# Two leading tiles instead of three pick five features by one-hot matmuls in a recommender kernel

## The edit

LEAD goes from 3 to 2. Tiles 0 and 1 still read the five features EXTRA by one-hot matmuls. Tile 2 now gathers 31 features, as later tiles do; its conversion of the extra indices, its eight builds of OHX on VectorE, its 40 one-hot matmuls on TensorE and ScalarE's copy of their result are gone, and its second split part has 15 features instead of 10. The buffer of the extra indices holds two tiles instead of three.

```diff
-EXTRA, LEAD = (23, 24, 30, 34, 35), 3
+EXTRA, LEAD = (23, 24, 30, 34, 35), 2
```

## What the kernel has to compute

```python
e = jnp.stack([tbl_0[ids[:, 0]], ..., tbl_38[ids[:, 38]]], axis=1)   # (2048, 39, 16)
for W in (W0, W1):                                                  # h starts as x0 = e
    Wr = W[:, :, 0].reshape(Hout, x0.shape[1], Hk)
    h = jnp.einsum('bfd,bqd,hfq->bhd', x0, h, Wr)
    outs.append(h)
z = jnp.sum(jnp.concatenate(outs, axis=1), axis=2)                  # (2048, 256)
h = jnp.concatenate([z, dense_ctx], axis=1)
h = jnp.maximum(h @ W_top1 + b_top1, 0.0)
h = jnp.maximum(h @ W_top2 + b_top2, 0.0)
y = h @ W_top3
```

## Baseline

| | whole span | 48 to 91 us (tile 0) | 91 to 137 us (tile 1) | 137 to 183 us (tile 2) |
|---|---|---|---|---|
| TensorE busy, us | 807.8 (93%) | 34.06 | 41.48 | 45.65 |
| VectorE busy, us | 597.2 (69%) | 31.07 | 38.37 | 34.70 |
| ScalarE busy, us | 525.8 (60%) | 20.30 | 29.71 | 29.95 |
| GpSimd busy, us | 559.6 (64%) | 33.86 | 36.86 | 36.26 |
| granted TensorE clock | 0.996 | 0.92 | 1.00 | 1.00 |

### Its profile

The page is one execution under the profiler, slowest core; times in us unless marked ns, Lnnn a source line. Parts: engine busy times, 40 slices in busy tenths (PEclk is TensorE's granted clock), DMA queues, the critical chain, the costliest instruction groups (busy, mean ns, idle before and its releaser), DMA issues.

```text
span 870.5 us, 15687 instructions
## 1 busy us (share of the span) xinstructions
PE 807.8 (93%) x5830; PEld 652.0 (75%) x5830; DVE 597.2 (69%) x947; ACT 525.8 (60%) x1061; POOL 559.6 (64%) x485
## 2 busy tenths in 40 slices
PE   0377899999999999999999999999999999999998
PEld 0344568787878888787878787878788887878885
DVE  3877885858686877767686858586868777583221
ACT  2444565757566675758474757576666757574634
POOL 5777787877878787878787877878787850000000
PEclk9999999999999999999999999999999999999999
DMA  8141012121211111111111121212121101000000
GB/s 246 35 148 47 5 28 40 22 47 19 50 14 38 26 31 33 32 36 28 39 29 39 24 45 21 47 17 51 15 47 17 31 8 50 15 22 15 20 1 0
DMA packets 36986, 32.17 MB, mean 37 GB/s; under 512 B 16955, under 2 KB 33611, under 8 KB 36654
## 3 DMA queue, kind: packets, MB, share of 16 engines
q1 hardware_dynamic: 21114, 24.86, 9.7%
q0 software_dynamic: 15392, 3.97, 6.1%
q10 hardware_dynamic: 404, 2.34, 0.9%
HBM read 20.61 MB, written 0.01 MB: 24 GB/s over the span
## 4 chain that ended last, share of the span: by engine, by line
PE 70%; DVE 7%; POOL 6%; SPq 5%; issue 4%; ACT 4%; DMA 3%; ACTq 0%
PE side_b L883 14%; PE acc L830 8%; PE acc L832 8%; PE acc L831 8%; PE ring L811 7%; POOL X L390 6%; SPq L334 5%; DVE ZL L619 3%; PE side_a L877 2%; DMA XB<-X 2%; DVE OH L647 2%; PE side_c L846 2%; PE side_b L877 2%; PE side_c L838 2%; PE side_b L879 2%
## 5 line engine op out<-in xcount | busy, mean ns | idle before, releaser
L390 POOL DMA_INDIRECT X<-tbl,idx x481 | 559.4, 1163 | 152.1 <-issue 146.3
L405 ACT ACTIVATE Z<-ring 128x512 f32<-128x512 f32 (+1 forms) x416 | 248.9, 600 | 105.8 <-PE ring L803 57.6
L611 DVE CAST ZH<-Z 128x1024 fp32r<-128x1024 f32 x192 | 134.2, 699 | 152.9 <-ACT Z L405 151.1
L619 DVE TENSOR_TENSOR ZL<-Z,ZH 128x1024 fp32r<-128x1024 f32 x192 | 233.8, 1218 | 1.8
L830 PE MATMUL acc<-ZH,W0H 128*128 128x512 f32 x384 | 222.3, 579 | 10.1 <-DVE ZL L619 10.0
L883 PEld LDWEIGHTS side_b<-G,W 128*128 128x128 f32 x1248 | 153.5, 192 | 7.4 <-ACT G L465 0.2
L811 PE MATMUL ring<-XT,SEL 117*128 117x512 bf16 x384 | 155.4, 407 | 0.8 <-ACT Z L405 0.8
L883 PE MATMUL side_b<-G,W 128*128 128x128 f32 x1248 | 154.2, 275 | 0.0
L832 PE MATMUL acc<-ZH,W0L 128*128 128x512 f32 x384 | 152.3, 396 | 0.0
L831 PE MATMUL acc<-ZL,W0H 128*128 128x512 f32 x384 | 151.5, 395 | 0.0
L830 PEld LDWEIGHTS acc<-ZH,W0H 128*128 128x128 f32 x384 | 76.1, 198 | 22.5 <-DVE ZL L619 20.3
(11 more groups left out here) (127 smaller groups left out, 1056.1 us busy)
## 6 DMA issues: line engine op xcount, KB each, us to landing
XB<-X SPq DMA_DIRECT2D x512, 20.0 KB
idxb<-sids SPq DMA_DIRECT2D x16, 512.0 KB, 4.0
X<-tbl,idx POOLq DMA_INDIRECT x481, 5.1
W<-w1t SPq DMA_DIRECT2D x1, 2496.0 KB, 9.0
G<-w ACTq DMA_DIRECT2D x1, 1472.0 KB, 15.6
idxb_extra<-xids SPq DMA_DIRECT2D x1, 960.0 KB, 20.8
G<-sel SPq DMA_DIRECT2D x1, 526.5 KB
WT2S<-wt SPq DMA_DIRECT2D x1, 512.0 KB, 8.6
```

The lines of the kernel that those rows point to most:

```text
L390: nc.gpsimd.indirect_dma_start(out=X[:, t % 2, f * D:(f + 1) * D], out_offset=None, in_=tables[f], in_offset=bass.IndirectOffsetOnAxis(ap= ...
L405: A(Z[0:rows, zslots(g).start + k, :], ring[u % BANKS][0:rows, :], ACT.Square).then_inc(z_done, 1)
L611: nc.vector.tensor_copy(ZH[:, slots(g), :], Z[:, zslots(g), :]).then_inc(zh_done, 1)
L619: TT(ZL[:, slots(g), :], Z[:, zslots(g), :], ZH[:, slots(g), :].bitcast(F32), ALU.subtract).then_inc(zl_done, 1)
```

## Measured

Change in run time: +0.26%.

The changed kernel takes 875.33 us (median; 873.81 to 877.12) against 873.26 us for the kernel before (870.95 to 874.80). The ratio is 1.0026, with a 95% interval of 1.0019 to 1.0034: 2.1 us slower by the medians.

What follows compares the result with a forecast made beforehand. The prediction took TensorE and GpSimd to be close to the limit through the first half. It summed 873.4 + 2.2 (late stage) + 0.3 (wider splits) + 1 (clock) = 876.9 us, range 874.2 to 879.4.

Steps and rivals of the forecast that it cites:

- The main cause: Third tile's split: it starts only when the last gather has landed; five more gathers exceed its 3.3 us of slack.
- The date: Third tile's last gather: data at about 124.7 us, 3.9 us after ScalarE came, with 1 us given back for faster gathers.
- What is caught up behind the wait: Third tile's stage: TensorE's early matmuls, 1.2 us of removed matmuls and 1.75 us less ScalarE idling leave 2.2 us late.
- the wider splits: Split of the third tile, now with more gathered features: claimed to add 0.3 us.
- The clock: TensorE after the stall of 4 us or more: a lower granted clock, counted as about 1 us.
- Later tiles: Tiles after the third: they keep slack, the fourth landed 6 us early; the end follows TensorE, so nothing is won back.
- The other side: Third tile: faster gathers land near 122 us, ScalarE hardly waits, about 872.5 us; within 0.2% 22%, faster by over 0.2% 5%.

## Looking back

### Why the prediction was right, and where its terms were off

The prediction said 876.9 us, 3.5 us slower, with a range of 874.2 to 879.4; measured were 875.33 us and 2.1 us slower.

**The main cause was named rightly and is shown.** A tile's split (ScalarE and VectorE part the gathered values into three bf16 parts) cannot start until the tile's last gather has landed, and five more gathers push that date for the third tile past the moment at which ScalarE comes for the data. In the changed kernel ScalarE idles 5.76 us there; before, it did not wait, and the split starts at 126.71 instead of 120.81. The five gathers added to the unchanged kernel made the same wait (5.79 us) and took it from 873.20 to 877.11 us; two gathers instead of five made no wait and no difference (ratio 1.0004); five gathers spread over five tiles with room for them cost nothing that shows (ratio 1.0000, 0.9987 to 1.0014). Against it stands what is removed: the one-hot taken out without the gathers made the kernel 4.8 us faster (868.43 against 873.20).

The two do not simply add up: 3.9 - 4.8 would be 0.9 us faster, and the change is 2.1 us slower (the ratios are 1.0050 and 0.9949, each known to 0.0016 or better, and 1.0026). The traces show what gets lost, between markers: VectorE's first cast (L609) of a tile's layer one marks its start, and the third tile is made ready in the second one's layer one, tile 1. ScalarE ends the square (L405) ahead of the split 27.52 us after that marker in the kernel before, and 25.83 us after it with the one-hot taken out and no gathers added. In the changed kernel it is ready just as early, after 25.83 us, and with VectorE's eight builds put back after 27.55. But this gain of 1.7 us is lost in the wait: the split starts 31.58 us after the marker, when the data have landed and not when ScalarE comes. What is saved behind the split is kept.

**The date.** The prediction put the data at 124.7 us, 3.9 us after ScalarE had come for them, and had taken off 1 us because gathers would run faster without VectorE's one-hot builds beside them. The split started 5.9 us later than before. Of that, 1.3 us is the start of this run (the last gather of tile 1 began at 77.29 instead of 76.00). Without that the data came 4.6 us late, and 0.7 us was missing. The 1 us was wrong: from the last gather of tile 1 to the 31st of tile 2 (31 gathers on) 47.45 us passed before and 47.19 after, 0.26 less, and the five profiled kernels that keep the builds and have no gather added in between, the one before among them, took from 47.16 to 47.77 us. The long gathers that the prediction laid to the builds stand beside another instruction: one of 1.79 us at 108.50 in the trace of before starts inside VectorE's subtraction (L619) of 108.27 to 109.48, and one of 1.80 us stands at 108.58 after, without any build (the last section).

**What is caught up behind the wait.** Of the 3.9 us by which the data were to come late, 2.2 were to be left at the end of the stage; the rest, 1.7 us, was to be caught up for three reasons: TensorE does the one-hot matmuls that come next while ScalarE waits, the 40 matmuls that go save 1.2 us, and ScalarE's idling for them (1.75 us before 124.05) disappears. From the start of the split to the next tile's marker 17.99 us passed before and 16.42 after: 1.57 us, so the size holds. The reasons are seen when the stretch is parted where TensorE begins to turn the split values (L838). The rows are, in this order, those of before, after, the one-hot taken out without the gathers, and the five gathers with all of the one-hot kept (L842 there):

```profile
129.90 0.63 PE L838 MATMUL side_c<-IDB,X 128*117 128x128 bf16 x8 [1.24 <-DVE X L631]
134.19 0.63 PE L838 MATMUL side_c<-IDB,X 128*117 128x128 bf16 x8 [1.49 <-DVE X L631]
127.23 0.63 PE L838 MATMUL side_c<-IDB,X 128*117 128x128 bf16 x8 [1.40 <-DVE X L631]
135.83 1.08 PE L842 MATMUL side_c<-IDB,X 128*117 128x128 bf16 x8 [1.98 <-DVE X L635]
```

| | split to turn, us | turn to marker, us |
|---|---|---|
| before | 9.09 | 8.90 |
| after | 7.48 | 8.94 |
| one-hot taken out, no gathers, no wait | 7.81 | 8.92 |
| five gathers waited for, one-hot kept | 7.18 | 10.47 |

With all of the one-hot kept, the wait alone shortens the first part by 1.91 us: TensorE does these matmuls during the wait, and their result is there when ScalarE comes for it. Without a wait, their removal alone shortens it by 1.28 us. So the reasons were right, but they are two ways to much the same gain, not a sum: together, with the wider splits in it, they give 1.61 us.

**The clock.** This is the term that was mis-sized: about 1 us was counted for the clock that TensorE loses after the stall. It does lose it: the mean granted clock is 0.88 from 120 to 132 us and 0.98 from 132 to 144, against 1.00 in both before, and soon after the 3.21 us of idling a matmul of 128x320 takes 0.62 us instead of 0.31, which is 1.2 GHz instead of 2.4. The windows of after, in the columns us, busy time of TensorE, weight loads, VectorE, ScalarE and GpSimd, clock, DMA share, GB/s:

```profile
120.00:132.00 12.00, 8.58 (x63) 6.04 (x63) 5.19 (x7) 6.24 (x16) 9.54 (x9) 0.88 0.13 26
132.00:144.00 12.00, 10.51 (x71) 8.58 (x71) 7.89 (x12) 6.19 (x12) 9.54 (x8) 0.98 0.16 23
```

But the slow matmuls end before TensorE waits for the split (1.49 us for L631, up to 134.19), the chain that ended last holds none of them, and from the turn on 8.94 us pass, against 8.90 before. In this run the clock cost nothing. That is no rule: in the profiled run with the five gathers added and the one-hot kept, the slow matmuls began with the turn (1.08 us instead of 0.63), which everything behind waits for, and the stretch from the turn to the marker took 1.57 us more. What the lower clock costs depends on the matmuls that it falls on; how many of the 20 runs of the changed kernel paid for it (they reach from 873.81 to 877.12 us) no trace shows.

**How the terms met the time.** With 0 for the clock the sum is 873.4 + 2.2 + 0.3 = 875.9 us, 0.6 above the median. With the date as it was, 4.6 us late, and the 1.6 us caught up, it is 876.4, and the profiled run won 1.4 us back in later tiles, where the prediction had put nothing. So the mechanism and the direction were foreseen; that the number came as near as 1.6 us is in part luck, since the date was 0.7 us too early and the clock 1 us too much.

**Later tiles.** The claim that nothing is lost there holds: the first splits waited for a gather only twice in the whole run, 6.54 us in the tile before (5.3 to 6.7 us in all these kernels) and 5.76 us here. The number given for it, that the fourth tile's data had landed 6 us early, was too high: the gather began 7.18 us ahead of the split, and 2.2 to 3.5 us of it are the landing. With the five gathers not waited for in the third tile, the fourth waited 2.76 us, and the kernel took 876.52 us against 873.20. The changed kernel escapes that because the whole schedule has moved: its last gather of the fourth tile begins 4.30 us ahead of the split. That nothing is won back does not hold for the profiled run: of its 1.4 us, 0.91 stand in the layer one of tile 3, which takes 46.05 us after and with the one-hot taken out alone, and 46.96 to 47.01 in the five kernels that keep all of the one-hot. Why was not traced.

**The other side.** The way to a faster kernel, gathers that run fast enough without the builds for the data to land near 122 us, did not occur: they would have had to win more than 3 us and won 0.26.

**What stays open.** The 4.8 us of the removal are more than the 2.95 us by which its trace shortens this tile. And whether VectorE's share of them (one conversion and eight builds) is all swallowed by the wait is not settled: with those builds put back into the changed kernel the split started at 126.61 us instead of 126.71 and the profiled run was only 0.53 us longer in this tile, but the ratio to the kernel before rose from 1.0026 to 1.0048, 1.9 us, and the profiled run shows that loss in later tiles.

### What to carry to other kernels

When work moves from busy engines to one that looks idle in its stage, compare dates, not loads: look up when the last piece lands on the new engine and when its consumer comes for it. Up to that slack the move is free, as two gathers were, and past it every engine behind an in-order consumer stops; slack must be counted to the landing, not to the issue. What other engines save ahead of such a wait is lost in it, as 1.7 us were here; only what they save behind it counts. If a piece does not fit in the tile where it arises, the next tiles have to be looked at as well, because lateness travels with the queue.

### What the runs showed of the hardware

GpSimd waits for no semaphore after the start (0.30 us of issue stand before each gather), and still it does not run at a pace of its own. A gather that starts while VectorE is idle takes 0.98 us on average (88 gathers, 130 to 700 us of the trace of before); one that starts inside VectorE's fp32 subtraction of two SBUF tensors (ZL<-Z,ZH, L619) takes 1.41 us on average and up to 2.32 (147 gathers), and the median one ends 0.82 us after that subtraction ends. One that starts inside a one-hot build (L647) takes 0.97 us (65 gathers). The changed kernel shows one of them above: the gather of 1.65 us at 121.28 started inside the subtraction of 120.89 to 122.12 and ended at 122.93, 0.81 us behind it. The Trainium skill, SBUF — State Buffer, section "Who interferes with whom", says that a VectorE instruction with two SBUF inputs contends with a GpSimd instruction that reads SBUF, and that whoever issues first holds the shared ports for its whole instruction while the other blocks.
GpSimd also keeps step with the tile: in the tiles 4 to 10 of the changed kernel the last gather starts 5.55 to 5.56 us ahead of its split in every tile, and before it was 9.94 to 9.95 in the tiles 5 to 10. Such waits would explain it; no run tests that.

The time from the issue of the last gather to the start of the split that waits for it differed from run to run with the same number of gathers: 2.23 us in the changed kernel, 2.42 with the builds kept, 3.50 with the gathers alone.
